# wout's rows padded to 112, and the sum of eight FFN factors divided between accumulating DMA and VectorE

### What does this kernel compute?

```python
x = x + attn(layernorm(x))         # a, b = tanh(x Wa^T + ba), tanh(x Wb^T + bb)
                                   # h_t = a_t h_(t-1) + b_t;  attn = xn + h Wout^T + bout
x = x + xattn(layernorm(x), ctx)   # q, k from ctx;  softmax(q k^T), then xn @ attention^T
x = x + ffn(layernorm(x))          # einsum('btd,rde->bte', xn, factors) / sqrt(8) + bias
```

### What does the change do?

`wout` is laid out as 112 rows in place of 97 (the added rows are zeros and are not used). The factors' sum is cut in eight pieces of 0.5 MB in place of four of 1 MB. Three pieces are still summed by accumulating DMAs. For the other five the seven further factors are loaded plainly by SyncE into a ring of four stage buffers, and VectorE adds them, 35 additions of 128 x 1024 placed between its other work. The first residual, `rows + xn1`, becomes one ScalarE operation, `rows * (rstd + 1) + shift`; GpSimd adds the 1. `inv_spread` and `inv_all` reuse `qT` and `kT`.

```diff
@@ -36,9 +36,11 @@
 FRONT = OWN
 XT = FRONT + OWN
 KD, KC, MT = D // P, C // P, T // P
-F_HALVES, F_PIECES = D // HALF, 2
+F_HALVES, F_PIECES = D // HALF, 4
+STAGES = 4
 F_ROWS = KD // F_PIECES
 BIAS_HI, BIAS_LO = S, S + 32
+WOUT_ROWS = 112
 
...
@@ -56,6 +58,10 @@
 
 ROWS = "E0 E2 E4 M0 E6 A0 A2".split(), "E1 E3 E5 M1 E7 M2 M3 A1 A3".split()
 
+
+BY_DMA = [(0, 3), (1, 2), (1, 3)]
+BY_VECTOR = [(h, a, r) for h in range(F_HALVES) for a in range(F_PIECES) if (h, a) not in BY_DMA for r in range(1, R)]
+
...
@@ -130,9 +136,11 @@
         spread = sb("spread", [P, XT + 2 * OWN])
         rstd, shift = sb("rstd", [P, XT + 2 * OWN]), sb("shift", [P, XT + 2 * OWN])
         neg_max, row_sum, row_inv = sb("neg_max", [P, MT]), sb("row_sum", [P, MT]), sb("row_inv", [P, MT])
-        inv_spread = sb("inv_spread", [P, MT, P])
-        inv_all = sb("inv_all", [P, T])
-        w_most = sb("w_most", [P, MATRICES, 4])
+        inv_spread = qT[:, :].rearrange("p (m c) -> p m c", c=P)
+        inv_all = kT
+        stage = sb("stage", [P, STAGES, F_ROWS * HALF])
+        grown = sb("grown", [P, XT])
+        w_most = sb("w_most", [P, MATRICES, F_PIECES + 2])
         w_s = sb("w_s", [P, MATRICES, 5])
 
...
@@ -175,6 +185,9 @@
         def maxima(n):
 
             return sum(MAX_PIECES[:n]) + 2 * n
+
+        def f_piece(h, a):
+            return f_sum[:, h, a * F_ROWS * HALF:(a + 1) * F_ROWS * HALF]
 
         def turn_buffer(event):
@@ -219,11 +232,13 @@
             for i in range(OWN):
                 sp.dma_start(rows[:, i, :], x_in[FRONT + i]).then_inc(x_loaded[FRONT + i], 16)
             sp.dma_start(fbias_all[:, :], fbias_in.partition_broadcast(P)).then_inc(fbias_loaded, 16)
-            for h in range(F_HALVES):
-                for a in range(F_PIECES):
-
-                    sp.dma_start(f_sum[:, h, a * F_ROWS * HALF:(a + 1) * F_ROWS * HALF], f_in[h, a, 0])\
-                      .then_inc(f_loaded[h][a], 16)
+            for h, a in sorted(((h, a) for h in range(F_HALVES) for a in range(F_PIECES)),
+                               key=lambda piece: (piece not in BY_DMA, piece)):
+                sp.dma_start(f_piece(h, a), f_in[h, a, 0]).then_inc(f_loaded[h][a], 16)
+            for n, (h, a, r) in enumerate(BY_VECTOR):
+                if n >= STAGES:
+                    sp.wait_ge(stage_added, n - STAGES + 1)
+                sp.dma_start(stage[:, n % STAGES, :], f_in[h, a, r]).then_inc(stage_loaded[n % STAGES], 16)
             for h in range(F_HALVES):
                 for t in range(OWN):
@@ -244,44 +259,30 @@
                 gp.wait_ge(ln_spread, n + 1)
                 gp.tensor_tensor(rstd[:, n:n + 1], spread[:, n:n + 1], minus_half[:, :], ALU.pow).then_inc(ln_rstd, 1)
                 gp.wait_ge(ln_rstd, n + 1)
+                if FRONT <= n < XT:
+                    gp.tensor_scalar(grown[:, n:n + 1], rstd[:, n:n + 1], 1.0, None, ALU.add).then_inc(ln_grown, 1)
                 gp.tensor_scalar(shift[:, n:n + 1], moments[:, n, 0:1], rstd[:, n:n + 1], -1.0, ALU.mult, ALU.mult)\
                   .then_inc(ln_shift, 1)
 
 
-            first = [(0, a, r) for r in range(1, R) for a in range(F_PIECES)]
-            second = [(1, a, r) for r in range(1, R) for a in range(F_PIECES)]
-            adds = []
-            while first:
-                adds += first[:2] + second[:1]
-                del first[:2], second[:1]
-            adds += second
-
-            def add_factors(n):
-                for h, a, r in adds[:n]:
-
+            def add_factors(r):
+                for h, a in BY_DMA:
                     if r == 1:
                         gp.wait_ge(f_loaded[h][a], 16)
                     else:
-                        gp.wait_ge(f_added[h][a], 16 * (r - 1))
-                    gp.dma_start(f_sum[:, h, a * F_ROWS * HALF:(a + 1) * F_ROWS * HALF], f_in[h, a, r],
-                                 accum_op=ALU.add).then_inc(f_added[h][a], 16)
-                del adds[:n]
+                        gp.wait_ge(f_added[h, a], 16 * (r - 1))
+                    gp.dma_start(f_piece(h, a), f_in[h, a, r], accum_op=ALU.add).then_inc(f_added[h, a], 16)
 
             for n in range(XT):
                 deviation(n)
-            for t in range(OWN):
-
-                gp.wait_ge(xn1_ready, FRONT + t + 1)
-                gp.tensor_tensor(rows[:, t, :], rows[:, t, :], xn1[:, t, :], ALU.add).then_inc(residual_ready, 1)
-                add_factors(1)
+            for r in range(1, 6):
+                add_factors(r)
+            deviation(XT)
             add_factors(6)
-            for t, n in enumerate((2, 3, 4, 5)):
-                deviation(XT + t)
-                add_factors(n)
-            deviation(XT + OWN)
-            add_factors(2)
-            deviation(XT + OWN + 1)
-            add_factors(len(adds))
+            deviation(XT + 1)
+            add_factors(7)
+            for n in range(XT + 2, XT + OWN + 2):
+                deviation(n)
             gp.wait_ge(fbias_loaded, 16)
             for t in range(OWN):
@@ -310,7 +311,13 @@
                 if n < FRONT:
                     normalise(n, front[:, n, :], front[:, n, :]).then_inc(xn1_ready, 1)
                 else:
-                    normalise(n, xn1[:, n - FRONT, :], rows[:, n - FRONT, :]).then_inc(xn1_ready, 1)
+                    t = n - FRONT
+                    normalise(n, xn1[:, t, :], rows[:, t, :]).then_inc(xn1_ready, 1)
+
+                    act.wait_ge(ln_grown, t + 1)
+                    act.wait_ge(xn1_ready, n + 1)
+                    nc.scalar.activation(rows[:, t, :], rows[:, t, :], ACT.Identity, bias=shift[:, n:n + 1],
+                                         scale=grown[:, n:n + 1]).then_inc(residual_ready, 1)
 
             def normalise_x1(t):
...
@@ -545,29 +553,48 @@
                  .then_inc(w_max, 1)
 
             def factors_max(h, a):
-                dve.wait_ge(f_added[h][a], 16 * (R - 1))
-                largest(FACTORS + h, a, slice(0, P), f_sum[:, h, a * F_ROWS * HALF:(a + 1) * F_ROWS * HALF])
+                if (h, a) in BY_DMA:
+                    dve.wait_ge(f_added[h, a], 16 * (R - 1))
+                else:
+                    dve.wait_ge(stage_added, BY_VECTOR.index((h, a, R - 1)) + 1)
+                largest(FACTORS + h, a, slice(0, P), f_piece(h, a))
+
+            added = []
+
+            def add_staged(count):
+                for _ in range(count):
+                    n = len(added)
+                    h, a, r = BY_VECTOR[n]
+                    if r == 1:
+                        dve.wait_ge(f_loaded[h][a], 16)
+                    dve.wait_ge(stage_loaded[n % STAGES], 16 * (n // STAGES + 1))
+                    if n:
+
+                        dve.wait_ge(stage_added, n)
+                    V.tensor_tensor(f_piece(h, a), f_piece(h, a), stage[:, n % STAGES, :], ALU.add)\
+                     .then_inc(stage_added, 1)
+                    added.append(n)
 
             def mixer_max():
                 dve.wait_ge(wout_loaded, 16)
                 dve.wait_ge(mix_consts, 2)
-                largest(MIXER, 0, slice(0, BIAS_LO + 1), woutT[:, :])
+                largest(MIXER, 0, slice(0, BIAS_LO + 1), woutT[0:BIAS_LO + 1, :])
 
             def largest_spread(n):
...
@@ -615,26 +642,36 @@
             energy_max(1)
             xn1_statistics(7)
             low_probs(0)
+            add_staged(1)
             scan(0)
+            add_staged(1)
             energy_max(2)
+            add_staged(1)
             energy_max(3)
             low_mixer()
+            add_staged(1)
             low_probs(1)
+            add_staged(1)
             scan(1)
             energy_max(4)
             low_states()
+            add_staged(1)
             energy_max(5)
             low_probs(2)
+            add_staged(1)
             first_result(0)
             x1_statistics(0)
             first_result(1)
             low_probs(3)
+            add_staged(1)
             energy_max(6)
             low_probs(4)
+            add_staged(1)
             energy_max(7)
             low_xn2(0)
             x1_statistics(1)
             low_probs(5)
+            add_staged(1)
             first_result(2)
             x1_statistics(2)
             low_xn2(1)
@@ -642,34 +679,45 @@
             first_result(3)
             inverses()
             low_probs(7)
+            add_staged(1)
+            x1_statistics(3)
+            add_staged(3)
             attended(0, 0), attended(1, 0)
-            x1_statistics(3)
             low_xn2(2)
-            factors_max(0, 0)
+            add_staged(3)
             attended(0, 1)
-            factors_max(0, 1)
-            largest_spread(FACTORS + 0)
             low_xn2(3)
+            add_staged(4)
             attended(1, 1)
             second_result(0)
+            factors_max(0, 0), factors_max(0, 1)
+            second_result(1)
+            factors_max(0, 2), factors_max(0, 3)
+            largest_spread(FACTORS + 0)
+            attended(2, 0)
```

(38 more changed lines are left out.)

### What did one profiled run look like?

One profiled execution on the slowest core, in us unless ns is written; L12 is line 12 of the kernel. 1 busy time (PEld: TensorE's weight loads), 2 busy tenths in 40 slices (PEclk: granted clock), 3 DMA queues, 4 the chain that ended last, 5 costly groups with the idle time before them and its releaser, 6 DMA issues.

```text
span 246.3 us, 2306 instructions; the slowest of 8 cores (241.2 to 246.3 us)
## 1 busy us (share of the span) xinstructions
PE 190.3 (77%) x717; PEld 97.2 (39%) x717; DVE 113.6 (46%) x160; ACT 72.7 (30%) x79; POOL 57.7 (23%) x75
## 2 busy tenths in 40 slices
PE   7977300999999991489899708629996959999994
PEld 6425100744744540436454205203533433544441
DVE  1055003681993894066704010478592089378111
ACT  0047500377675630371510031000733023142000
POOL 1013000219922120411412024001321672300000
PEclk9997955688888886578888855855886777899999
DMA  6995899400999999999999999999999970012221
GB/s 161 296 332 168 265 282 337 156 27 9 196 213 214 214 213 214 214 216 214 216 217 213 213 214 213 214 214 209 193 206 198 196 154 0 0 43 88 86 84 44
DMA packets 8317, 44.06 MB, mean 179 GB/s; under 512 B 1041, under 2 KB 1041, under 8 KB 4210
## 3 DMA queue, kind: packets, MB, share of 16 engines
q0 software_dynamic: 4032, 29.36, 58.4%
q1 hardware_dynamic: 4274, 14.56, 18.7%
HBM read 41.82 MB, written 2.10 MB: 178 GB/s over the span
## 4 chain that ended last, share of the span: by engine, by line
DMA 65%; PE 19%; issue 4%; POOL 4%; SPq 2%; DVE 2%; ACT 1%; POOLq 0%; DVEq 0%; ACTq 0%
DMA f_sum<-f_in 51%; PE ps_rows L706 16%; DMA woutT<-wout_in 13%; PE ps_turn L688 3%; POOL rows L291 2%; SPq L216 1%; DVE stats L458 1%; POOL rows L275 1%; PE ps_rows L723 1%; SPq L207 1%; POOL f_sum L266 1%; ACT front L307 1%; ACT f_first L307 1%; DVE w_most L544 0%; POOL rstd L245 0%
## 5 line engine op out<-in xcount | busy, mean ns | idle before, releaser
L706 PE MATMUL ps_rows<-pt_hi,turned_b 128*128 128x512 f16 x128 | 50.0, 464 | 9.1 <-DVE turned_b L516 9.1
L266 POOL DMA_DIRECT2D f_sum<-f_in x28 | 25.8, 989 | 94.1 <-DMA f_sum<-f_in 94.1
L688 PE MATMUL ps_turn<-ident,front 128*128 128x128 f32 x96 | 18.4, 359 | 17.7 <-ACT front L307 17.7
L706 PE MATMUL ps_rows<-pt_lo,turned_b 128*128 128x512 f16 x64 | 29.9, 467 | 0.0
L307 ACT ACTIVATE front<-rows,shift,rstd 128x1024 f32<-128x1024 f32 x8 | 9.9, 1240 | 66.1 <-POOL shift L247 66.1
L706 PEld LDWEIGHTS ps_rows<-pt_hi,turned_b 128*128 128x128 f16 x128 | 14.7, 115 | 30.9 <-issue 30.9
L706 PE MATMUL ps_rows<-f_first,turned_a 128*128 128x512 f16 x96 | 25.0, 424 | 0.0
L688 PEld LDWEIGHTS ps_turn<-ident,front 128*128 128x128 f32 x96 | 15.5, 186 | 22.8 <-issue 22.5
L245 POOL TENSOR_TENSOR rstd<-spread,minus_half 128x1 f32<-128x1 f32 x16 | 11.1, 695 | 52.9 <-DVE spread L465 52.9
L706 PE MATMUL ps_rows<-f_sum,turned_a 128*128 128x512 f16 x96 | 20.9, 379 | 0.0
L544 DVE TENSOR_REDUCE w_most<-f_sum 128x1 f32<-128x2048 f32 x4 | 9.1, 2283 | 22.0 <-DMA f_sum<-f_in 22.0
(11 more groups left out here) (75 smaller groups left out, 231.0 us busy)
## 6 DMA issues: line engine op xcount, KB each, us to landing
f_sum<-f_in POOLq DMA_DIRECT2D x28, 1024.0 KB, 14.2
f_sum<-f_in SPq DMA_DIRECT2D x4, 1024.0 KB, 21.5
turned_b<-ctx_in SPq DMA_DIRECT2D x4, 512.0 KB, 7.0
front<-x_in SPq DMA_DIRECT2D x4, 512.0 KB, 11.6
rows<-x_in SPq DMA_DIRECT2D x4, 512.0 KB, 21.6
out<-rows SPq DMA_DIRECT2D x8, 256.0 KB, 2.2
wabT<-wab_in SPq DMA_DIRECT2D x1, 512.0 KB, 13.4
fbias_all<-fbias_in SPq DMA_DIRECT2D x1, 512.0 KB, 19.2
```

The lines of the kernel that those rows point to most:

```text
L266: gp.dma_start(f_sum[:, h, a * F_ROWS * HALF:(a + 1) * F_ROWS * HALF], f_in[h, a, r], accum_op=ALU.add).then_inc(f_added[h][a], 16)
L688: last = nc.tensor.transpose(ps[:, k * P:(k + 1) * P], src[:, k * P:(k + 1) * P], ident[:, :])
L706: done = mm(ps, stationary(a), moving(b), start=first and n == 0, stop=last and n == 2)
```

### How long did it take before?

| what | before |
|---|---|
| median of 3 runs | 246.87 us (246.67 to 247.23) |
| span of the profiled execution, slowest core | 246.3 us |
| that core's granted TensorE clock, mean | 0.787 |
| TensorE busy | 190.3 us (77%) |
| VectorE busy | 113.6 us (46%) |
| ScalarE busy | 72.7 us (30%) |
| GpSimd busy | 57.7 us (23%) |
| DMA moved | 44.06 MB, mean 179 GB/s |

### Did it help?

Run time went up by 2.5%.

| | before | after |
|---|---|---|
| median | 246.67 us (246.23 to 247.23, 5 runs) | 252.6 us (252.24 to 253.8, 5 runs) |
| ratio, 95% interval | | 1.0253 (1.022 to 1.0286) |
| span of the profiled execution | 246.3 us | 250.7 us |
| TensorE busy | 190.3 us | 189.7 us |
| VectorE busy | 113.6 us | 153.1 us |

The kernel became 2.5% slower. Medians are over all executions; the ratios and their intervals use only executions in the faster of the two states that a program on eight cores shows. The profiled execution after has cores 6 and 7 at a higher granted clock than the rest; the core shown, the slowest, has 0.783, close to the 0.787 of the core shown before.

What follows compares the result with a forecast made beforehand. The prediction took the kernel to be bound by loads where the change acts, with TensorE, in order, waiting on them. Its sum was 247 - 15 - 18 + 4 = 218 us, range 207 to 231 us.

Steps and rivals of the forecast that it cites:

- wout, 15 us: At TensorE's 16.0 us wait for the first spread of maxima: `wout` lands around 25 us, returning about 15 us.
- DMA work, 112 us in place of 144: On the DMA queues: 54 us of accumulating plus 58 us of added plain loads, 112 us in place of 144.
- Later waits, 18 us less: TensorE's 33.8 us of waits on LayerNorm rows, low halves and the first factor half's maxima: 18 us to go.
- New waits, 3 to 4 us: 35 VectorE additions, 43 us, many in idle time; some ahead of what TensorE needs add 3 to 4 us.
- The way to slower, 252 us: VectorE blocks on stage loads, GpSimd holds LayerNorm behind five rounds; the end becomes 252 us; slower given 0.05.
- The residual on ScalarE, no cost: The first residual moves about 5 us of work to ScalarE and should cost nothing.

### Why was the prediction wrong?

The forecast was 218 us, from 247 less 15 for `wout`, less 18 for the later waits, plus 4 for new ones. The kernel took 252.6 us. The step that failed is the last term, the new waits.

Some words used below: a spread is the matmul by which TensorE turns the per-partition maxima of a matrix, from which its scale is made; there is one for each factor half. A low half is the low-order float16 part of a tile, which VectorE makes once TensorE has turned the tile.

- **wout, 15 us: right.** It was expected to land around 25 us and to return 15 us. VectorE read it at 24.62 us in place of 40.94 us, and with only `wout` laid over 112 rows the kernel took 231.0 us, 15.8 us less. From issue to landing the load took 33.1 us over 97 rows and 16.7 us over 112. The Trainium skill, in "DMA: Bandwidth & Descriptors", section "Why a DMA increments its semaphore by 16 and not by 1", says that the number of engines that carry a copy is the largest one, up to 16, that divides the size of its slowest dimension on both sides. Here that dimension is the rows, so by that rule 97 rows go to one engine and 112 to sixteen. The trace agrees in that the load over 112 rows landed in half the time; it was not read how many engines carried it.
- **DMA work, 112 us in place of 144: right.** The queues took 56 us for the accumulations and 56 us for the added plain loads. But SyncE waited 156.9 us in all for VectorE's additions to free one of the four stage buffers, and so the total did not set the end.
- **Later waits, 18 us less: near in size, with one of the waits rising.** The 18 us were to come out of 33.8 us: 26.8 us of TensorE's waits on LayerNorm rows and low halves, and 7.0 us at the first factor half's spread. The 26.8 us fell by 16.3 us, to 10.5 us; with only `wout` laid over 112 rows these waits were 35.9 us, so it was the rest of the change that shortened them. The 7.0 us rose to 15.6 us, which is part of the failed term below.
- **New waits, 3 to 4 us: this step failed.** The additions were priced as 43 us, most of them in VectorE's idle time, and their busy time was 44.7 us. The waits that they and their place bring were mis-sized. At the two factor spreads TensorE waited 15.6 and 16.6 us, in all 32.2 us, beside 7.0 us before: 25.2 us of new waits. VectorE runs in program order, and the last additions and the maxima of each factor half stand behind the low half of a fourth tile, which waits for TensorE. The forecast named additions in front of what TensorE needs, and the last eleven ahead of the second half's scale, but gave all of them 3 to 4 us. It did not count that in the kernel before both spreads stood ahead of these low halves, and that the change moved them behind. Another 9.2 us came in the waits on gates and exponentials, from 0.7 to 9.9 us. Of these, 5.0 us stand behind the residual on ScalarE (below). The others come after the first addition, for whose load VectorE stands idle 12.0 us ahead of the scan; that link was read from the trace and not tested alone.
- **The way to slower, 252 us: its number came true by luck.** It named VectorE blocked on stage loads and GpSimd holding LayerNorm behind five rounds of accumulating transfers. Both waits are there, 17.5 us and 11 us. But the same work in another order on VectorE took 238.4 us with the hold left as it was and 13.0 us of waits for stage loads. And with GpSimd's LayerNorm freed from the fifth round for the first tile, or for the first two, the kernel took 252.7 and 251.3 us: the wait only moved to the next tile.
- **The residual on ScalarE, no cost: not borne out by the trace.** ScalarE's busy time rose by 4.6 us, beside the 5 us forecast. But the four operations stand ahead of the first gates, and TensorE waits 5.0 us for the second gate; with only `wout` changed that gate was done 4.5 us sooner and TensorE did not wait for it. Whether those 5 us reach the end was not tried; TensorE's next long wait, 8.8 us, is for GpSimd, which the transfers held.

**The main cause of the outcome:** against the gain of `wout` alone, the kernel lost 21.6 us to the rest of the change, and 14.2 us of them are VectorE's order around the two spreads. The same changed kernel, with the additions and maxima moved ahead of the two low halves that wait for TensorE, and three further additions moved ahead of the scaled factors' low halves, took 238.4 us in place of 252.6 us; no work was added or taken away. The amount of arithmetic weighs less: with each addition made on 32 of 1024 columns, 36 us less on VectorE, and the order kept, the kernel still took 245.2 us.

What stays open is the other 7.4 us between 238.4 and 231.0 us. The trace of the reordered kernel offers TensorE's 4.8 us for the gate behind the residual, the first stage wait ahead of the scan, the second spread's wait that is still 9.6 us, and the hold on LayerNorm; none was separated. Part of the gap lies behind the second spread: from there to the end a core took 29.6 to 30.2 us with `wout` alone and 32.6 to 38.0 us in the reordered kernel.

### What carries over to other kernels?

Work that is put on an engine with idle time has to be placed as well as priced: list what the engine does between the operation it last waits for and the one that others wait for, since all that stands between them can come onto the path. Put what depends only on loads ahead of what waits for another engine, above all where that work frees the buffers that let the next loads start. And time each part of a combined change alone: here one part gave 15.8 us and the other took 21.6 us, and together they hid each other.

### What did the runs show of the hardware?

Cores of one execution were spread far more after than before, in step with the granted clock. In the changed kernel, the view of cores:

```profile
core 5: 250.7 us, clock 0.783
core 6: 240.7 us, clock 0.872
core 7: 237.5 us, clock 0.863
```

Another execution of it has cores 2 to 5 at 0.862 to 0.879, which ended between 236.5 and 239.8 us, and the others at 0.783 to 0.800, between 245.9 and 251.1 us. In the kernel before, a core at 0.874 ended at 243.9 us and one at 0.790 at 244.0 us; with `wout` alone, cores at 0.884 to 0.895 and at 0.808 to 0.826 all ended between 226.1 and 229.4 us. In both of these the factors' transfers are most of the chain that ended last (51% and 68% of the span). In the changed kernel they are 20%, and the matmuls of the attention and the FFN (L754) are 37%. I read it so that TensorE had slack for a lower clock before and has less of it now; no run tested that alone. Core 7 did not wait less than core 5: its waits for the two factor spreads were 33.3 us, beside 32.2 us. Its TensorE was busy for 171.7 us, beside 189.7 us.

Neighbouring cores of one die can be granted different clocks at the same time. In the changed kernel, from 115 to 135 us, TensorE was busy throughout or nearly so on cores 4 to 7. Cores 4 and 5 were granted 0.81 and cores 6 and 7 the full clock.

The clock was also lower right after a long wait. In the 17 us from 203 us on, 15.5 us of them the wait for the second spread, the granted clock of the core shown was 0.57, near the lower level of 1.2 GHz. TensorE's first matmuls behind the second spread, in the changed kernel and in the kernel before:

```profile
218.71 7.92 PE L754 MATMUL ps_rows<-f_first,turned_a 128*128 128x512 f16 x24
...
216.73 5.34 PE L706 MATMUL ps_rows<-f_first,turned_a 128*128 128x512 f16 x24
```

The 96 matmuls after these took 20.88 us in both. The kernel before has no wait in front of this place, nor has the one with `wout` alone, where the 24 took 5.34 us as well.
